# The first turn of the rows: TensorE transposes, or transposing transfers of split rows

### What is the reference?

```python
x = x + tanh(g_xattn[0]) * L0_xattn(layernorm(x), ctx, ctx)
h = layernorm(x).reshape(2048, 256)
scores = sigmoid(h @ gate_w.T)                    # router, 32 experts
# best 4 of 8 groups, best 8 experts, normalized weights -> combine
g = silu(einsum('th,eih->tei', h, w_gate))
u = einsum('th,eih->tei', h, w_up)
x = x + tanh(g_ffn[0]) * (einsum('tei,ehi->th', g * u * combine, w_down) + shared(h))
```

### What was edited?

The rows are split into fp16 parts before they are turned. ScalarE casts `stage` to the high parts and VectorE subtracts for the low parts, both into `split_rows` in SBUF. SP then issues, for each of the 16 tiles, one transposing transfer of 128x512 fp16 (128 KB) that writes the four blocks of `hT_hi` and `hT_lo` at once, as one tensor `hT_both`. `split_rows` has two buffers, so the splits of step n wait for the transfers of step n - 2. TensorE makes no transposes in this stage; its first two units and its logits wait for the transfers. The two later turns of rows are as before.

```diff
-        hT_hi = sb("hT_hi", [P, KC, TOK], F16)
-        hT_lo = sb("hT_lo", [P, KC, TOK], F16)
+        hT_both = sb("hT_both", [P, 2 * KC, TOK], F16)
+        hT_hi, hT_lo = hT_both[:, 0:KC, :], hT_both[:, KC:2 * KC, :]
+        split_rows = sb("split_rows", [P, 2, 2, 2 * D], F16)
...
             sp.dma_start(flat(TM), ctxT_in).then_inc(ctxT_loaded, 16)
+
+            for n in range(NT // 2):
+                sp.wait_ge(rows_split, n + 1)
+                for h in range(2):
+                    c = slice((2 * n + h) * P, (2 * n + h + 1) * P)
+                    sp.dma_start_transpose(hT_both[:, :, c], split_rows[:, n % 2, h, :]).then_inc(turned_in[n % 2], 16)
...
             def odd_rows(n):
-                since(act, turns[0].turned, n - 1)
+                since(act, rows_split, n - 1)
...
+            def rows_hi(n):
+                act.wait_ge(turns[0].rows_ready, n + 1)
+                act.wait_ge(odd_rows_ready, n + 1)
+                if n >= 2:
+                    act.wait_ge(turned_in[n % 2], 32 * (n // 2))
+                nc.scalar.activation(split_rows[:, n % 2, :, 0:D], stage[:, 2 * (n % 2):2 * (n % 2) + 2, :], ACT.Copy)\
+                    .then_inc(rows_hi_done, 1)
...
             for n in range(NT // 2):
+                rows_hi(n)
...
-                turn_hi(turns[0], n, 4 + n % 3)
...
+            def rows_lo(n):
+                dve.wait_ge(rows_hi_done, n + 1)
+                nc.vector.tensor_tensor(split_rows[:, n % 2, :, D:2 * D], stage[:, 2 * (n % 2):2 * (n % 2) + 2, :],
+                                        split_rows[:, n % 2, :, 0:D], ALU.subtract).then_inc(rows_split, 1)
...
+                rows_lo(n)
                 if n + 2 < NT // 2:
+                    dve.wait_ge(rows_split, n + 1)
                     even_rows(n + 2)
-                turn_lo(turns[0], n, 4 + n % 3)
...
-            for n in range(NT // 2):
-
-                since(pe, turns[0].lo_done, n - 2)
-                if n < 4:
-
-                    pe.wait_ge(mix_done, 4 + n + 1)
-                pe.wait_ge(odd_rows_ready, n + 1)
-                turn(turns[0], n, n % 2, 4 + n % 3)
-                if n in GATES_AFTER:
-                    u = GATES_AFTER.index(n)
-                    pe.wait_ge(turns[0].lo_done, 2 * u + 2)
-                    gate_up(0, u)
+            def rows_turned(n):
+                pe.wait_ge(turned_in[n % 2], 32 * (n // 2 + 1))
+
+            pe.wait_ge(mix_done, B)
+            for u in range(2):
+                rows_turned(2 * u)
+                rows_turned(2 * u + 1)
+                gate_up(0, u)
             pe.wait_ge(gw_split, 2)
             for t in range(NT):
                 if t % 2 == 0:
-                    pe.wait_ge(turns[0].lo_done, t // 2 + 1)
+                    rows_turned(t // 2)
```

More of the change, by code:

```diff
@@ L223, in two_layers @@
         turns = [Turn(f"turn{n}") for n in range(3)]
+        rows_hi_done, rows_split = sem("rows_hi_done"), sem("rows_split")
+        turned_in = [sem("turned_in0"), sem("turned_in1")]
         ew_loaded = [sem("ew_loaded0"), sem("ew_loaded1")]
@@ L726, in even_rows @@
             def even_rows(n):
-                since(dve, turns[0].turned, n - 1)
                 c = 2 * n
```

### Where does the old version spend its time?

One profiled execution on the slowest core, in us unless ns is written; L12 is line 12 of the kernel. 1 busy time (PEld: TensorE's weight loads), 2 busy tenths in 40 slices (PEclk: granted clock), 3 DMA queues, 4 the chain that ended last, 5 costly groups with the idle time before them and its releaser, 6 DMA issues.

```text
span 1189.5 us, 22100 instructions
## 1 busy us (share of the span) xinstructions
PE 1125.5 (95%) x8056; PEld 738.4 (62%) x8056; DVE 815.7 (69%) x1693; ACT 376.7 (32%) x566; POOL 368.9 (31%) x532
## 2 busy tenths in 40 slices
PE   4689999999999999999888999999998999999998
PEld 3355656656656566566555777777766666666665
DVE  7698777777777777777974566666665655555543
ACT  4522222222222222223134454555444222222222
POOL 7323232232332322323513356554456100000000
PEclk9699999999999999999876899999988999999999
DMA  5201111111111110110000000000000000000000
GB/s 209 98 31 44 31 42 43 43 43 29 40 43 43 43 41 32 43 43 14 1 9 1 10 11 10 1 9 9 10 10 1 1 1 19 1 18 0 18 1 18
DMA packets 10946, 33.13 MB, mean 28 GB/s; under 512 B 1680, under 2 KB 1680, under 8 KB 10768
## 3 DMA queue, kind: packets, MB, share of 16 engines
q1 hardware_dynamic: 10896, 32.45, 8.3%
HBM read 28.25 MB, written 2.10 MB: 26 GB/s over the span
## 4 chain that ended last, share of the span: by engine, by line
PE 80%; DVE 10%; POOL 3%; ACT 3%; issue 3%; DMA 1%; SPq 0%; DVEq 0%; POOLq 0%; ACTq 0%
PE ps L1219 22%; PE ps L1220 22%; PE ps L1221 22%; PE ps L1414 3%; PE ps L1411 2%; PE ps L1365 2%; DVE X L935 2%; PE ps L1362 2%; POOL TM L434 2%; PE ps L1389 1%; PE ps L1392 1%; PE ps L1391 1%; ACT sT_hi L607 1%; POOL stage L446 1%; DVE stats L688 1%
## 5 line engine op out<-in xcount | busy, mean ns | idle before, releaser
L404 POOL TENSOR_TENSOR H_lo<-prod,H_hi 128x512 f16<-128x512 f32 x136 | 157.6, 1159 | 379.7 <-DVE H_hi L817 343.6
L935 DVE SCALAR_TENSOR_TENSOR X<-ps,weight,X 128x256 f32<-128x256 f32 x544 | 224.7, 475 | 0.0
L1219 PE MATMUL ps<-hT_hi,ew_hi 128*128 128x512 f16 x544 | 207.8, 382 | 4.7 <-DVE ew_lo L802 4.0
L1220 PE MATMUL ps<-hT_lo,ew_hi 128*128 128x512 f16 x544 | 207.7, 382 | 0.0
L1221 PE MATMUL ps<-hT_hi,ew_lo 128*128 128x512 f16 x544 | 207.5, 381 | 0.0
L541 ACT ACTIVATE act_s<-ps 128x512 f32<-128x512 f32 x136 | 81.1, 597 | 360.7 <-PE ps L1221 360.7
L810 DVE SCALAR_TENSOR_TENSOR prod<-ps,act_s 128x512 f32<-128x512 f32 x136 | 94.0, 691 | 102.3 <-ACT act_s L541 98.1
L1219 PE MATMUL ps<-ew_hi,H_hi 128*128 128x256 f16 x544 | 148.8, 274 | 3.6 <-POOL H_lo L404 3.6
L1220 PE MATMUL ps<-ew_lo,H_hi 128*128 128x256 f16 x544 | 148.9, 274 | 0.0
L1221 PE MATMUL ps<-ew_hi,H_lo 128*128 128x256 f16 x544 | 148.9, 274 | 0.0
L661 ACT ACTIVATE act_s<-ps,cols 128x512 f32<-128x512 f32 x96 | 65.9, 687 | 175.2 <-PE ps L1221 175.0
(11 more groups left out here) (221 smaller groups left out, 2225.6 us busy)
## 6 DMA issues: line engine op xcount, KB each, us to landing
ew_raw<-in_wexp SPq DMA_DIRECT2D x34, 384.0 KB, 3.0
pc_raw<-in_wrest SPq DMA_DIRECT2D x16, 480.0 KB, 3.2
TM<-in_ctx SPq DMA_DIRECT2D x4, 512.0 KB, 8.3
X<-in_x SPq DMA_DIRECT2D x4, 512.0 KB, 9.0
TM<-in_ctxT SPq DMA_DIRECT2D x1, 2048.0 KB, 7.8
out_x<-X SPq DMA_DIRECT2D x4, 512.0 KB, 2.6
qa<-H_hi SPq DMA_DIRECT2D x24, 64.0 KB, 2.0
rows<-in_rows SPq DMA_DIRECT2D x1, 658.0 KB, 4.4
```

Of the source, the lines that this page charges most:

```text
L404: nc.gpsimd.tensor_tensor(H_lo[:, u % 4, :], prod[:, u % 2, :], H_hi[:, u % 4, :], ALU.subtract)\
L935: last = nc.vector.scalar_tensor_tensor(X[:, tile, :], ps[:, 4 + 2 * (u % 2) + t // 2, (t % 2) * D:(t % 2) * D + D], of, X[:, tile, :], AL ...
L1219: nc.tensor.matmul(o, a_hi, b_hi, start=start, stop=False, **kw)
L1220: nc.tensor.matmul(o, a_hi, b_lo, start=False, stop=False, **kw)
```

### What were the times without the change?

| | before |
|---|---|
| median of three runs | 1190.96 us |
| three runs | 1195.38, 1190.96, 1186.62 us |
| span of the profiled execution (the page states no other time for it) | 1189.5 us |
| PE busy | 1125.5 us, 95% |
| DVE busy | 815.7 us, 69% |
| ACT busy | 376.7 us, 32% |
| chain that ended last | PE 80%, DVE 10%, POOL 3%, ACT 3%, issue 3%, DMA 1% |
| 35 to 40 us | PE 1.97, DVE 4.86, ACT 2.05 of 5 us; granted clock 0.50; DMA 0.80 |
| 40 to 45 us | PE 5.00, DVE 3.58, ACT 2.79 of 5 us; granted clock 0.50; DMA 0.54 |
| 45 to 50 us | PE 5.00, DVE 2.08, ACT 2.94 of 5 us; granted clock 0.91; DMA 0.00 |
| 50 to 55 us | PE 3.16, DVE 2.78, ACT 3.08 of 5 us; granted clock 1.00; DMA 0.01 |
| 70 to 100 us | PE 26.64, DVE 28.98, ACT 8.83 of 30 us; granted clock 1.00 |

### What did the forecast say?

The prediction took the chain to the router's logits, through sixteen transfers in series on SP's queue, as the bound: 3.0 us each, 48 us from about 43 us, logits 36 us later, end about 1,227 us, range 1,188 to 1,272.

### Did it help?

Run time went up by 1.2%.

In six runs each the changed kernel takes 1203.57 us (1197.65 to 1208.45) and the kernel before 1185.71 us (1184.46 to 1195.38). The ratio is 1.0125 with a 95% interval of 1.0079 to 1.0171: slower by 9 to 20 us. Before's median in 19 later runs on each of two other chips was 1191.44 and 1190.81 us, above the 1185.71 us of these six, so the loss may lie in the lower half of that interval; the changed kernel did not run there. The profiled executions have spans of 1189.5 and 1201.2 us, 11.7 us apart (the run of the second one took 1202.87 us).

The account below looks back on a forecast made before the run.

Parts of the forecast that it names:

- The direction, slower: Whole kernel: slower by over 1%, given a chance of 0.65, against 0.33 for within 1% and 0.02 for faster.
- the pace between 2.0 and 4.0 us: SP's queue: sixteen transposing transfers follow each other at 2.0 to 4.0 us each, ending the kernel at 1,211 to 1,243 us.
- the forecast's own sum: Router's logits: sixteen transfers at 3.0 us from about 43 us take 48 us, giving last rows at 91 us, not 55.
- They land from about 43 us: SP's queue: transfers land from about 43 us, behind the context's 2 MB, issued at 35.05 us and taking 7.8 us.
- The way to not slower: Rival: transfers overlap at the context load's rate, all turned by 51 us, end about 1,190 us; within 1% had 0.33.
- estimate of 1,263 us: SP's transfers: the skill's 1309 ns per 128x128 block, four blocks a transfer, gives 84 us and an end near 1,263 us.
- little is gained by moving the splits from PSUM to SBUF: ScalarE and VectorE still make eight high and eight low parts, 579 and 691 ns each, now from SBUF.
- What the logits lose the end loses: After the logits, VectorE's routing and TensorE's expert units follow without room, so 36 us later there ends at about 1,227 us.

### Why was the prediction wrong?

Main cause of the outcome: each transposing transfer holds SP's queue for 1.27 us whatever its size (64 to 256 KB were tried), and the change needs sixteen in series. That is 20.3 us of issue, begun at 39.8 us because the first low part of the rows is split only then. SP also stands still for 3.2 us, waiting for a split that ScalarE and VectorE make behind work on the first expert unit, and the last transfer lands 1.2 us behind its issue: the rows are all turned at 65.1 us. The stage that this replaced was over at 55.1 us. With nothing else in the way, eight transfers of twice the size in place of sixteen bring the last rows to the logits 5.8 us earlier (57.75 in place of 63.51) and the kernel from 1200.95 to 1192.57 us, to within 0.4% of the one before (ratio 0.9994 to 1.0040).

Where the 10.0 us at the logits lie, taken from run to run: 5.8 us in sixteen issues in place of eight; 1.6 us (65.15 - 63.51) in having two buffers for the split rows and in ScalarE's work on the first unit between the splits; 2.6 us (57.75 - 55.13) are left with eight transfers, where the last split ends at 53.7 us but its transfer needs 4.0 us more to be issued (2.1 us, the slowest of the eight) and to land. The 1.6 us are a net sum: eight buffers alone brought the last rows 2.3 us earlier and the other order alone 1.4, and in those runs one issue took 0.6 to 1.2 us longer than the rest. So parts of this size aren't told apart to better than about 1 us.

- The direction, slower, was right, and so was the mechanism: transfers in series on one queue that end behind the splits.
- Its size was wrong. The forecast was 1,227 us: sixteen transfers at 3.0 us each, 48 us, the logits 36 us late. Measured: a pace of 1.27 us, 20.3 us, the logits 10.0 us late and the kernel slower by 1.25% (0.79 to 1.71%). The step that failed is the pace between 2.0 and 4.0 us, taken from a copy inside SBUF that needs 2.0 us from issue to landing. That is how long one takes, not how often one can start. These need 2.5 us to landing, and the next is issued meanwhile. With 1.27 us in the forecast's own sum (16 x 1.27 from 43 us) the last rows come at 63.3 us, 8 us late, near what was measured; the wait of 3.2 us for a split the sum had at nothing. The range of 1,188 to 1,272 held the time by its width: it reached down to a copy that costs nothing.
- "They land from about 43 us", behind the 2 MB of the context, was close: the first is issued at 39.79 us and needs 3.5 us to land, so it lands at 43.3.
- The way to not slower, transfers that overlap and move at the rate of a load, was half true: they overlap in so far as the next is issued before the last has landed, and in their bursts they move some 220 GB/s, but the bursts stand 1.3 us apart. The Trainium skill ("Advanced Engine Details and Errata", X-Bar Transpose) says that such transfers are as fast as regular ones; the bursts agree, since plain copies of the same rows show about 220 GB/s as well (45 to 50 us, DMA view), but the issue doesn't: 1.27 us against 0.635.
- The Trainium skill's 1309 ns for a 128x128 block by DMA ("VectorE: DVE Perf Modes", The three transpose paths), scaled to four blocks, gave the forecast's estimate of 1,263 us. The trace disagrees with the scaling: two, four and eight blocks cost 1.25, 1.27 and 1.24 us of issue.
- That little is gained by moving the splits from PSUM to SBUF held: a high part takes 629 ns from SBUF and took 579 from PSUM, a low part 692 and 691.
- "What the logits lose the end loses" held in the stage: 10.0 us at the logits, 10.4 at the first addition to X, 11.7 between the profiled spans. From that addition to the end the profiled executions take 1124.7 to 1133.5 us over the kernels here (1128.3 before, 1129.6 after), in no order with the stage. They do line up with TensorE's granted clock between 600 and 800 us, far behind it: 0.94 in the shortest, 0.90 to 0.92 in the next four (before and after among them), 0.86 or 0.87 in the three longest. What sets that clock was not tried. So the stage's moments are read to a tenth of a microsecond, and totals only over many runs.

One loss was not foreseen: the buffer of normalized rows was freed by TensorE's transposes and is now freed by VectorE's low part. ScalarE, which before went on to its third tile at 36.4 us, waits until 39.80 (the changed kernel's timeline), since VectorE has statistics to finish first (start, duration; in brackets the idle time and what ended it):

```profile
39.08 0.69 DVE L819 TENSOR_TENSOR split_rows<-stage,split_rows 128x512 f16<-128x512 f32 x1
...
39.80 0.60 ACT L543 ACTIVATE stage<-X,shift,rstd 128x256 f32<-128x256 f32 x1 [4.31 <-DVE split_rows L819]
```

What that wait costs by itself was not tried.

### What carries over to other kernels?

Work that moves from an engine to transfers moves to the queue that issues them: price it as the number of instructions times the time that one holds the queue, and take issue to landing once, for the last. A transposing instruction had a price of its own here, nearly the same for 128x256, 128x512 and 128x1024, so lay the data out for few, large ones; the Trainium skill's rule to coalesce small transfers ("DMA: Bandwidth & Descriptors", Rules for kernel authors) is borne out by 1200.95 against 1192.57 us, and that between transfers of 128 and 256 KB. There is an end to it: a burst of 256 KB lasts about 1.25 us at some 215 GB/s (DMA view of the kernel with eight transfers, 45 to 50 us), as long as its issue, so by estimate a still larger transfer would gain little in pace; none was run. And when one limit is lifted, look for the next one near it: plain copies, more buffers and another order each gave back 1.4 to 3.5 of the 10.0 us by which the last rows came late.

### What was not expected of the hardware?

- A transposing instruction from SBUF to SBUF holds SP for 1.25, 1.27 and 1.24 us at 64, 128 and 256 KB; a plain copy of 128 KB in runs of 256 bytes for 0.635 us, and the load of 2 MB for 0.33 us.
- In five kernels with transposing transfers (eight buffers; the first units' work behind the splits; 32 transfers; and, with both of the first two changes, sixteen or eight) a single issue took longer, 1.81 to 2.42 us. In the changed kernel none did (1.31 at most).
- In each of these six kernels one transfer was late: it landed 3.7 to 4.6 us after its issue began. In the five the slow issue is the one right behind it; in the changed kernel SP was waiting for a split just then. In all six, one packet of 0.02 MB of another queue, which the DMA view names "instruction", falls between the late transfer's issue and its landing. In the kernel with sixteen transfers, 54 to 59 us:

```profile
q8 instruction: 1, 0.02, 1.8%
```

With plain copies such a packet passed between 54 and 56 us, when the copies so far had moved their data, and none was late (3.0 us at most). That the packet makes the transfer late, and the late transfer the next issue, fits all six but was not tried.
